# Expert blocks of a mixture-of-experts layer taken in pairs, with the gate/up bias added by VectorE

## The diff under test

The 71 blocks become 37 steps: 34 of two blocks and 3 of one. ScalarE and VectorE work on 512 columns at a time, two blocks of 256. The gate/up bias matmul goes; in its place VectorE adds a bias that a DMA has copied to all 128 partitions, one 128x512 operation per block from PSUM to SBUF, and the clips then read SBUF. For that VectorE reads each block's expert number into a register. The down bias stays on TensorE. TensorE reads the expert numbers one step ahead. GpSimd scatters block n-14, not n-8, behind the gather of block n; the rings still have eight buffers. The transposes use one PSUM bank per kind where they used two. In stage A the clearing, splitting and placing of the gate/up bias go.

```diff
-            gu_bias = sb("gu_bias", [P, 2, E, I], F32R)
+            gu_bias = sb("gu_bias", [P, E, GU])
...
+            sp.dma_start(gu_bias[:].rearrange("p e f -> p (e f)"),
+                         gate_up_b.rearrange("e f -> (e f)").partition_broadcast(P)).then_inc(gu_bias_loaded, 16)
...  (POOL)
-            AHEAD = 8
+            AHEAD = 14
...
-                    wait_count(pool, rowT_psum, n - UNROLL + 1)
+                    if n >= UNROLL:
+                        pool.wait_ge(rowT_psum, step_of[n - UNROLL] + 1)
...  (ACT)
+            for g in range(STEPS + 2):
+                if 0 <= g - 2 < STEPS:
+                    transposed_act(g - 2)
+                if 0 <= g - 1 < STEPS:
+                    activate(g - 1)
+                if g + 1 < STEPS:
+                    rows_rounded(g + 1)
+                if 0 <= g - 2 < STEPS:
+                    finish_down(g - 2)
...  (PE)
-                pe.matmul(acc, ones2[:], bias, start=True, stop=False)
...
+            def gate_up(g, i):
+                d, own = g % 2, slice(i * H, (i + 1) * H)
+                n = steps[g][i]
+                if i == 0:
+                    wait_count(pe, sum_ready, step_first(g - 1))
+                    pe.wait_ge(rowT_lo_ready, g + 1)
+                mm = split_product(gu_banks[:, 2 * d + i], rowT_hi[:, d, own], rowT_lo[:, d, own], gu_hi, gu_lo,
+                                   experts[n], KH, False)
+                mm.then_inc(gu_psum, 1)
+
+            def next_experts(g):
+                for m in steps[g]:
+                    experts[m] = pe.value_load(block_expert[0:1, m:m + 1], min_val=0, max_val=E - 1)
...
+            for g in range(STEPS + 2):
+                if g < STEPS:
+                    gate_up(g, 0)
+                if g + 1 < STEPS:
+                    rows_transposed(g + 1)
+                if 0 <= g - 2 < STEPS:
+                    down(g - 2)
+                if g < STEPS and len(steps[g]) == 2:
+                    gate_up(g, 1)
+                if g + 1 < STEPS:
+                    next_experts(g + 1)
+                if 0 <= g - 1 < STEPS:
+                    act_transposed(g - 1)
...  (DVE)
-            dve.memset(gu_bias[:].rearrange("p two e i -> p (two e i)").bitcast(F32), 0.0).then_inc(bias_cleared, 1)
...
+            def biased(g, i):
+                n = steps[g][i]
+                expert = dve.value_load(block_expert[0:1, n:n + 1], min_val=0, max_val=E - 1)
                 dve.wait_ge(gu_psum, n + 1)
-                dve.tensor_scalar(gate[:, d], bank[d][:, 0:I], LIMIT, 0.5, ALU.min,
+                dve.tensor_tensor(gu_sum[:, :, i * I:(i + 1) * I].unsqueeze(1),
+                                  gu_banks[:, 2 * (g % 2) + i].rearrange("p (o two i) -> p o two i", o=1, two=2),
+                                  gu_bias[:, ds(expert), :].rearrange("p e (i two) -> p e two i", two=2),
+                                  ALU.add).then_inc(sum_ready, 1)
+
+            def clipped(g):
+                cols = len(steps[g]) * I
+                dve.wait_ge(sum_ready, step_first(g + 1))
+                dve.tensor_scalar(gate[:, 0:cols], gu_sum[:, 0, 0:cols], LIMIT, 0.5, ALU.min,
                                   ALU.mult).then_inc(gate_ready, 1)
...
+            for g in range(STEPS + 2):
+                if 0 <= g - 1 < STEPS and len(steps[g - 1]) == 2:
+                    biased(g - 1, 1)
+                if 0 <= g - 2 < STEPS:
+                    act_low(g - 2)
+                if 0 <= g - 1 < STEPS:
+                    clipped(g - 1)
+                    gated(g - 1)
+                if g + 1 < STEPS:
+                    rows_low(g + 1)
+                if 0 <= g - 1 < STEPS:
+                    activated(g - 1)
+                if g < STEPS:
+                    biased(g, 0)
+                if 0 <= g - 1 < STEPS:
+                    for n in steps[g - 1]:
+                        tables_beside(n)
```

More of the change, by code:

```diff
@@ L97, in adaln_ffn_kernel @@
     T = B * S
+    PAIR = 2
+    PAIRED = (NB - 2) // 2 * 2
+    steps = [[n, n + 1] for n in range(0, PAIRED, 2)] + [[n] for n in range(PAIRED, NB)]
+    STEPS = len(steps)
+    step_of = {n: g for g, blocks in enumerate(steps) for n in blocks}
+    step_first = lambda g: steps[g][0] if 0 <= g < STEPS else (NB if g >= STEPS else 0)
     GT = 8
@@ L119, in memory @@
             return lambda name, shape, dt=F32: scope.enter_context(nc.sbuf_tensor(name, shape, dt))
-        bank = [ctx.enter_context(nc.psum_tensor(f"bank{i}", [P, 512], F32)) for i in range(8)]
+        gu_banks = ctx.enter_context(nc.psum_tensor("gu_banks", [P, 4, 512], F32))
+        bank = [gu_banks[:, i] for i in range(4)] + [
+            ctx.enter_context(nc.psum_tensor(f"bank{i}", [P, 512], F32)) for i in range(4, 8)]
         sb = memory(ctx)
@@ L149, in adaln_ffn_kernel @@
                 raw_dn = sb("raw_dn", [P, 2, KI, H])
-                raw_gb = sb("raw_gb", [P, E * GU // P])
                 raw_db = sb("raw_db", [P, E * H // P])
-                flat_gb = sb("flat_gb", [P, 2, E * GU // P], F32R)
                 flat_db = sb("flat_db", [P, 2, E * H // P], F32R)
@@ L199, in adaln_ffn_kernel @@
                 rows = sb("rows", [P, UNROLL, H])
[L200 to L208, removed]
+                rowT_hi = sb("rowT_hi", [P, 2, PAIR * H], F32R)
+                rowT_lo = sb("rowT_lo", [P, 2, PAIR * H], F32R)
+                gu_sum = sb("gu_sum", [P, 2, PAIR * I])
+                gate = sb("gate", [P, PAIR * I])
+                up = sb("up", [P, PAIR * I])
+                tanh = sb("tanh", [P, PAIR * I])
+                glu = sb("glu", [P, PAIR * I])
+                act = sb("act", [P, PAIR * I])
+                actT_hi = sb("actT_hi", [P, PAIR * I], F32R)
+                actT_lo = sb("actT_lo", [P, PAIR * I], F32R)
                 outs = sb("outs", [P, UNROLL, H])
@@ L312, in adaln_ffn_kernel @@
         bias_placed = sem("bias_placed")
+        gu_bias_loaded = sem("gu_bias_loaded")
+        sum_ready = sem("sum_ready")
         route_step = sem("route_step")
@@ L415, in adaln_ffn_kernel @@
         turn_bank = bank[0][:, 0:2 * NB].rearrange("p (v n) -> p v n", v=2)
-        W_DMAS, BIAS_DMAS, PLACE_DMAS = 2, 2, 6
+        W_DMAS, BIAS_DMAS, PLACE_DMAS = 2, 1, 2
         MIDDLE, FIRST, LAST, BEFORE, AFTER = range(5)
@@ L440, in _ @@
             sp.dma_start(router_sb[:], router_w.rearrange("(k p) e -> p k e", p=P)).then_inc(router_loaded, 16)
-            sp.dma_start(raw_gb[:], gate_up_b.rearrange("e (a f) -> (e a) f", a=P // E)).then_inc(bias_loaded, 16)
             sp.dma_start(raw_db[:], down_b.rearrange("e (a f) -> (e a) f", a=P // E)).then_inc(bias_loaded, 16)
@@ L454, in _ @@
             straight(B, 2, load)
-            sp.wait_ge(bias_step, 5)
-            sp.wait_ge(bias_cleared, 2)
+            sp.wait_ge(bias_step, 2)
+            sp.wait_ge(bias_cleared, 1)
             for half in range(2):
[L459 to L463, removed]
                 sp.dma_start(dn_bias[half:half + 1].bitcast(F32).rearrange("r e i -> r (e i)"),
                              flat_db[:, half, :].bitcast(F32)).then_inc(bias_placed, 16)
+            sp.dma_start(gu_bias[:].rearrange("p e f -> p (e f)"),
+                         gate_up_b.rearrange("e f -> (e f)").partition_broadcast(P)).then_inc(gu_bias_loaded, 16)
             sp.wait_ge(rowT_lo_ready, 1)
@@ L566, in _ @@
                 if m >= 0:
-                    pool.wait_ge(outs_ready, m + 1)
+                    pool.wait_ge(outs_ready, step_of[m] + 1)
                     pool.indirect_dma_start(
@@ L654, in _ @@
             a.wait_ge(slots_ready, 2)
[L656 to L696, removed]
+            def rows_rounded(g):
+                cols = len(steps[g]) * H
+                a.wait_ge(rowT_psum, g + 1)
+                a.activation(rowT_hi[:, g % 2, 0:cols], bank[4][:, 0:cols], ACT.Copy).then_inc(rowT_hi_ready, 1)
@@ new lines, in activate, with transposed_act, finish_down @@
+            def activate(g):
+                cols = len(steps[g]) * I
+                a.wait_ge(gate_ready, g + 1)
+                a.activation(tanh[:, 0:cols], gate[:, 0:cols], ACT.Tanh, scale=ALPHA).then_inc(tanh_ready, 1)
+            def transposed_act(g):
+                cols = len(steps[g]) * I
+                a.wait_ge(actT_psum, g + 1)
+                a.activation(actT_hi[:, 0:cols], bank[5][:, 0:cols], ACT.Copy).then_inc(actT_hi_ready, 1)
+            def finish_down(g):
+                blocks = steps[g]
+                a.wait_ge(down_psum, g + 1)
+                for n in blocks:
+                    wait_count(a, outs_stored[n % UNROLL], 16 * (n // UNROLL))
+                first = blocks[0] % UNROLL
+                a.activation(outs[:, first:first + len(blocks), :].rearrange("p b h -> p (b h)"),
+                             bank[6 + g % 2][:, 0:len(blocks) * H], ACT.Copy).then_inc(outs_ready, 1)
@@ L699, in _ @@
+            rows_rounded(0)
+            for g in range(STEPS + 2):
```

(130 more changed lines are left out.)

## What the kernel has to compute

```python
u = cond(x)                                  # diffusion/reaction step, 4096 tokens of 256 features
w = top2_softmax(u @ router_weight)          # 8 experts, two per token
gu = u @ gate_up_proj[e] + gate_up_bias[e]   # 256 -> 512; gate = even columns, up = odd ones
gate, up = min(gu[::2], 7), clip(gu[1::2], -7, 7)
act = (up + 1) * gate * sigmoid(1.702 * gate)
down = act @ down_proj[e] + down_bias[e]     # 256 -> 256
x = x + sum_e w[e] * down
x = x + fp8_ffn(prefix_softmax_pool(x))      # second layer, not touched by the change
```

## Baseline

| what | value |
|---|---|
| median of three runs | 481.8 us |
| profiled execution, its time | 479.12 us |
| profiled execution, its span | 477.2 us |
| PE busy in the span | 380.3 us (80%) |
| DVE busy | 371.4 us (78%) |
| ACT busy | 222.1 us (47%) |
| POOL busy | 191.4 us (40%) |
| stretch 180 to 230 us (expert blocks): PE / DVE / ACT / POOL busy | 50.00 / 42.09 / 23.82 / 37.36 us |
| granted TensorE clock in that stretch | 1.00 |

### Its profile

How to read it: one execution, slowest core, us unless ns; L and a number is a source line. 1 busy time by engine, 2 the same in 40 slices (tenths; PEclk the granted TensorE clock), 3 DMA queues, 4 the chain that set the end, 5 groups by cost and what they waited for, 6 DMA issues and landing times.

```text
span 477.2 us, 7966 instructions
## 1 busy us (share of the span) xinstructions
PE 380.3 (80%) x2333; PEld 322.9 (68%) x2333; DVE 371.4 (78%) x917; ACT 222.1 (47%) x490; POOL 191.4 (40%) x203
## 2 busy tenths in 40 slices
PE   0999888123499999999999999999359857888762
PEld 0788777122388888888888888888234536778651
DVE  8799997799387778888888877777199934687883
ACT  3646461000044444444444444444036635799972
POOL 4000000066546667777766666773500007012121
PEclk9988897555599999999999999999659988899995
DMA  6477751000222222322322232231299600023535
GB/s 202 160 220 238 221 159 46 0 0 1 70 85 90 80 89 89 97 89 90 93 94 78 91 96 67 93 90 50 76 345 355 237 2 0 1 44 46 89 53 124
DMA packets 39032, 49.50 MB, mean 104 GB/s; under 512 B 6126, under 2 KB 32626, under 8 KB 38994
## 3 DMA queue, kind: packets, MB, share of 16 engines
q0 software_dynamic: 10512, 21.38, 17.2%
q1 hardware_dynamic: 24258, 23.43, 15.3%
q10 hardware_dynamic: 4224, 4.19, 2.7%
HBM read 28.49 MB, written 21.36 MB: 104 GB/s over the span
## 4 chain that ended last, share of the span: by engine, by line
PE 62%; DVE 15%; issue 13%; ACT 6%; POOL 1%; DMA 1%; DVEq 0%; ACTq 0%; POOLq 0%
PE bank L904 32%; PE bank L901 5%; PE bank L865 4%; PE bank L895 3%; PE bank L920 3%; PE bank L830 2%; PE bank L831 2%; DVE flow L1271 2%; DVE is_q_home L1267 2%; DVE lift L1520 2%; PE bank L844 2%; ACT uT L642 2%; ACT scaled L764 1%; PE bank L1039 1%; DVE flow L1264 1%
## 5 line engine op out<-in xcount | busy, mean ns | idle before, releaser
L568 POOL DMA_INDIRECT y_rows<-outs,slot_dst x71 | 72.0, 1014 | 50.3 <-issue 30.6
L548 POOL DMA_INDIRECT rows<-u_rows,slot_src x71 | 72.1, 1016 | 24.8 <-issue 19.5
L675 ACT ACTIVATE tanh<-gate 128x256 f32<-128x256 f32 x71 | 29.6, 417 | 99.8 <-DVE gate L1319 99.8
L904 PE MATMUL bank<-gu_hi,rowT_lo 128*128 x142 | 57.1, 402 | 0.0
L904 PE MATMUL bank<-gu_hi,rowT_hi 128*128 x142 | 56.6, 399 | 0.0
L904 PE MATMUL bank<-gu_lo,rowT_hi 128*128 x142 | 56.4, 397 | 0.0
L535 POOL TENSOR_TENSOR flow<-flow,tile_no 128x568 bf16<-128x568 bf16 x8 | 16.4, 2046 | 94.6 <-DVE flow L1264 94.6
L1319 DVE TENSOR_SCALAR gate<-bank 128x256 f32<-128x256 f32 x71 | 30.1, 424 | 24.1 <-PE bank L904 23.9
L660 ACT ACTIVATE rowT_hi<-bank 128x256 fp32r<-128x256 f32 x71 | 27.0, 380 | 40.0 <-PE bank L895 40.0
L1337 DVE TENSOR_TENSOR actT_lo<-bank,actT_hi 128x256 fp32r<-128x256 f32 x71 | 30.1, 424 | 15.6 <-ACT actT_hi L680 15.2
L904 PE MATMUL bank<-dn_lo,actT_hi 128*128 x142 | 40.2, 283 | 0.0
(11 more groups left out here) (290 smaller groups left out, 1072.5 us busy)
## 6 DMA issues: line engine op xcount, KB each, us to landing
picks<-y_rows SPq DMA_DIRECT2D x16, 512.0 KB, 8.8
X<-in_x SPq DMA_DIRECT2D x8, 512.0 KB, 5.5
raw_gu<-in_L_ffn_gate_up_proj SPq DMA_DIRECT2D x8, 512.0 KB, 4.4
u_rows<-flow ACTq DMA_DIRECT2D x8, 512.0 KB, 4.1
out<-X SPq DMA_DIRECT2D x7, 512.0 KB, 6.7
out<-ffn_sum POOLq DMA_DIRECT2D x7, 512.0 KB, 5.7
raw_dn<-in_L_ffn_down_proj SPq DMA_DIRECT2D x8, 256.0 KB, 5.1
rows<-u_rows,slot_src POOLq DMA_INDIRECT x71, 2.8
```

The source lines that it names most:

```text
L548: pool.indirect_dma_start(out=rows[:, s, :], out_offset=None, in_=u_rows, in_offset=bass.IndirectOffsetOnAxis(ap=slot_src[:, n:n + 1], axi ...
L568: pool.indirect_dma_start(out=y_rows, out_offset=bass.IndirectOffsetOnAxis(ap=slot_dst[:, m:m + 1], axis=0), in_=outs[:, m % UNROLL, :], i ...
L675: a.activation(tanh[:, s % 2], gate[:, s % 2], ACT.Tanh, scale=ALPHA).then_inc(tanh_ready, 1)
L904: mm = pe.matmul(acc, left[:, part, :], right[:, ds(expert), part, :].rearrange("p e f -> p (e f)"), start=False, stop=(part == parts - 1 ...
```

## Timing with the edit

The edit hardly moved the run time (-0.48%).

| | before | after |
|---|---|---|
| median of 20 runs each | 480.39 us | 478.28 us |
| ratio of the times, 95% interval | | 0.9952 (0.9932 to 0.9972) |
| profiled span | 477.2 us | 474.6 us |
| last eviction of the expert blocks ends (start + duration) | 338.86 us | 336.40 us |

The account below looks back on a forecast made before the run. TensorE was taken to bound the expert stretch. 16 us gained on the blocks, about 1 us more at the start and about 2 us lost in filling and draining made some 15 us less: 467 us, between 457 and 478.

Parts of the forecast that it names:

- About 0.22 us a block off TensorE's path: In the expert blocks, removing the gate/up bias matmul saves about 0.22 us on each of 71 blocks, 16 us.
- The full 0.31 us: From the gate/up bias matmul's start to the first product, all on TensorE's path; saving it gives up to 22 us.
- VectorE's eight wide operations take 4.96 us a pair and just fit: In the expert blocks, six operations at 0.684 us and two clips at 0.427 us fit the 5.16 us pace.
- Two register reads come on top and hold the pair at 5.2 to 5.5 us in places: On VectorE, expert number reads and waits between dependent operations slow some pairs from 5.16 us to 5.2 to 5.5 us.
- the strongest way to a slower kernel: VectorE's reads and bias-add-to-activation chain push pairs over 5.9 us, total about 488 us; chance of slower 0.09.
- About 1 us more at the start: Before the expert blocks, dropping the 3.47 us bias clearing gains only about 1 us, as loading x also holds the start.
- About 2 us lost in filling and draining: At both ends of the expert stretch, a pipeline of longer steps costs about 2 us.
- GpSimd has just the pace: In the expert blocks, GpSimd's scatter and gather take 2.59 us, just the new pace; longer gather lead allows some lag.

## Looking back

### Why the prediction was right in its direction and wrong in its size

**The main cause.** The forecast was 467 us (457 to 478) and the time was 478.28: just outside, with the right sign and a seventh of the gain. Some 6.6 us of the missing gain are one register read on VectorE, that of the expert number of a pair's second block, in the steps in which VectorE also makes the small tables for the second layer. With nothing changed but the place of this read, ahead of the table operations, the kernel took 471.68 us and not 478.28, and the steps of 5.80 to 6.19 us fell to 5.32 to 5.47 us. Of the rest, filling and draining cost 4.7 us where 2 were forecast, and 1 us forecast at the start didn't come; the forecast also started from 481.8 us, the median of three runs, where twenty gave 480.39.

**About 0.22 us a block off TensorE's path: right, where TensorE sets the pace.** A pair takes 5.34 us in the steps without tables against 5.79 us for two blocks before, 0.22 us a block. The full 0.31 us didn't come, as was allowed for: the first product behind the transposes takes 0.32 us to the next, with or without a bias matmul.

**VectorE's eight wide operations take 4.96 us a pair and just fit: right.** Six operations measured 684 to 700 ns and the two clips 440 and 443 ns, about 5.0 us as a sum of durations; in the plain steps VectorE still waited for TensorE.

**Two register reads come on top and hold the pair at 5.2 to 5.5 us in places: the step that failed.** It had the reads as a small addition, and left out the table operations that share the engine in blocks 20 to 48, with the waits of the sequencer (the part of the engine that issues its instructions) between them. A read takes 0.75 us from the register load to the start of the operation that uses it. Behind the issue of a running operation of 0.68 us it is hidden; behind a table operation whose end the sequencer waits for, it is bare. Twelve steps of 34 pairs took 5.96 us on average, 12 x 0.62 = 7.4 us over the pace of the plain ones (5.34 us). The one step whose table operations have no wait behind them took 5.30 us. The forecast named the reads as the strongest way to a slower kernel, with over 5.9 us a pair and 488 us; that pace came, but in these twelve steps alone. The Trainium skill, "Perfetto Trace Analysis", section "DVE / Act Engine Instruction", says that an instruction for the engine goes to a queue where it waits for its semaphores, and that the sequencer is then free for the next. The trace agrees for the plain steps (bias adds at 302.09 and 303.04 us, with only 0.27 us of waiting for TensorE between them, the read unseen). Behind the tables that freedom is gone, since the wait there is one of the sequencer itself: the read began 0.04 us after the last table operation had ended.

**About 1 us more at the start: not seen.** The clearing of the bias, 3.47 us on VectorE, went, and the first gather still began at 123.22 us against 122.83 us before. In three more executions with the same code up to there it began at 122.25 to 122.84 us.

**About 2 us lost in filling and draining: mis-sized.** Filling cost 4.1 us by the gate operations and the end 0.6 us. From the first gather to the first gate/up matmul it took 7.12 us against 5.05 us before: TensorE began its transposes only with a second block's rows there, 1.1 us later, and then paused for 1.66 us until they were split. Together these are 2.1 us of the lag. After that TensorE did almost all of two blocks' products at half clock (0.50 granted, 1.2 GHz), until about 136 us, where before it had full clock (1.00) from about 132 us. Two single blocks at the front didn't lessen the lag (4.81 us). When the same order ran with the read moved as well, the clock was full from about 131 us and TensorE's pauses were the same; counted from the first gather, the gate of block 3 then lagged by 3.2 us and not 4.8. So the low clock is a part of the loss, and not the larger one in that order; why it rose so much sooner in one execution, and how the 4.1 us of the pairs divide further, stays open.

**GpSimd has just the pace: it didn't bind.** Its tables and its scatters stayed as they were when the move of the read ahead of the tables brought the steps down to 5.3 to 5.5 us. In that trace, from 187 to 272 us, no engine waits for a gather or a scatter; but GpSimd itself waits for another engine only 1.5 us in these 85, so it is near its limit too.

### What to carry to other kernels

The register read on VectorE cost nothing here while an operation that was issued ahead of it ran, and its full 0.75 us where it followed a wait of the sequencer; so read ahead, as the change did on TensorE and not on VectorE, and place the read where the engine waits anyway. Before counting an engine's new work against its room, list everything that runs there in each stretch, small side work and its waits too: the average of the stretch hid the twelve steps in which those waits laid the read open. Longer pipeline steps also lengthen the filling: here the first gate/up matmul came 2.1 us later behind the first gather.

### What the runs showed of the hardware that was not expected

- A read of one 32-bit number from SBUF into a register of VectorE takes 0.31 us for the load and 0.19 us for the register operations, 0.75 us with the address and the gaps between them, more than a 128x512 float32 operation at 0.68 us.
- The turn from transposes to products costs TensorE about 0.08 us: 0.32 us from the first product to the second (303.08 to 303.40 us), 0.23 us between the others, also where the first product follows other products and not transposes (301.32 to 301.55 us).
- Unchanged code after the last eviction varied from execution to execution: from its start to the end of the span it took 138.58 us in the profile of the changed kernel (474.6 - 336.02) and 141.37 us in that of the kernel with the second block's read moved ahead of the tables (469.9 - 328.53), so these two spans differ by only 4.7 us, though the last eviction came 7.5 us sooner. The mean granted clock of the two executions was 0.881 and 0.868.
